# Graph attention's preparation in units of four tiles, its splitting on VectorE and ScalarE, early edge loads, and QKV norms in two groups

## The edit

The preparation handles units of four tiles. x is loaded in units into three slots; the statistics are followed by norms in five groups of units. Turned tiles go out in 128x512 copies, and Wh leaves PSUM two tiles at a time on ScalarE instead of VectorE. The second computation of s1 as rows is replaced by one transpose at the end. The maximum no longer follows the mean in VectorE's order; the mean is copied at the end. The multiplication of the 16 blocks moves from GpSimd to VectorE, and the blocks go through VectorE and ScalarE as a pipeline with three buffers. Five of the six edge buffers belong to both functions, and GpSimd starts their loads in the preparation. In `project_qkv` the norms are taken for the first four tiles and then for the other 28, and both normalisations run on ScalarE.

The diff, cut to its core:

```diff
 def graph_prepare(nc, io, keep):
+    UNITS = NT // TPC
+    SLOTS_X = 3
+    BLOCKS = 2 * NC
+    GROUPS = ((0, 1), (1, 3), (3, 5), (5, 7), (7, 8))
+    GROUP_AFTER = {0: 1, 2: 2, 4: 3, 6: 4}
...
         @block.sync
-            for q in range(4):
-                sp.dma_start(x[:, 8 * q:8 * q + 8, :], ...).then_inc(x_in[q], 16)
+            load_x(0)
...
+            for unit in range(1, UNITS):
+                load_x(unit)          # a unit over 2 waits for xn_done of the unit 3 before
...
+        @block.gpsimd
+            pool.memset(wh[:, :, :, D:DA], 1.0).then_inc(set_up, 1)
+            pool.wait_ge(x_in[2], 16)
+            for p in range(len(keep.edge)):
+                pool.dma_start(keep.edge[p][:], io["adj"][0 if p < 4 else 1, :, p % 4 * 8:p % 4 * 8 + 8, :]).then_inc(keep.adj_in[p], 16)
+            pool.wait_ge(max_done, 1)
+            pool.partition_all_reduce(ca[:], cm[:], P, bass.bass_isa.ReduceOp.max).then_inc(all_max, 1)
...
         @block.tensor
+            turn(0)
+            for unit in range(UNITS):
+                if unit + 1 < UNITS:
+                    turn(unit + 1)
+                if unit == 0:
+                    pe.wait_ge(wa_kept, 1)
+                pe.wait_ge(xt_kept, (unit + 1) * KC)
+                for pair in range(2):
...
                     for b in range(2):
+                        tok = slice((2 * pair + b) * P, (2 * pair + b + 1) * P)
+                        for k in range(KC):
+                            last = pe.matmul(ps_w[pair][:, b * 512:b * 512 + C + 2 * H], xt[unit % 2][:, k, tok], w[:, k, :],
+                                             start=k == 0, stop=k == KC - 1)
                     last.then_inc(wh_done, 1)
-                    pe.wait_ge(rows_kept, i * 2)
-                    for k in range(KC):
-                        last = pe.matmul(ps_r[b][0:H, 0:P], w[:, k, C + H:C + 2 * H], xt[:, b, k, :], start=k == 0, stop=k == KC - 1)
-                    last.then_inc(rows_done, 1)
+            pe.wait_ge(s1_ordered, 1)
+            pe.transpose(ps_r[:, 0:P], s1c.rearrange("p h t -> p (h t)"), ident[:]).then_inc(s1_turned, 1)
...
         @block.scalar
+            for unit in range(UNITS):
+                keep_turned(unit)
+                if unit in GROUP_AFTER:
+                    roots(GROUP_AFTER[unit])
+                if unit > 0:
+                    keep_rows(unit - 1)
+            keep_rows(UNITS - 1)
...
+            for i in range(BLOCKS + 1):
+                if i < BLOCKS:
+                    act.wait_ge(val_done, i + 1)
+                    act.activation(part(i)[:, :, 0:DA], val[:, i % 3], ACT.Copy).then_inc(hi_done, 1)
...
+                else:
+                    act.wait_ge(rest_done, i)
+                    act.activation(part(i - 1)[:, :, DA:2 * DA], val[:, (i - 1) % 3], ACT.Copy).then_inc(mid_done, 1)
-        @block.gpsimd
...
-                    pool.tensor_tensor(val[:, n % 2, e], wh[:, tiles, :, :].rearrange("p t h d -> p (t h) d"),
-                                       spread(f[:, tiles, :].rearrange("p t h -> p (t h)"), 2, DA), ALU.mult).then_inc(val_done, 1)
...
         @block.vector
+            stats(0)
+            scales(0)
+            normalise(0)
             dve.wait_ge(wa_done, 1)
             dve.tensor_copy(w[:, :, C:C + 2 * H], ps_m[:, 0:KC * 2 * H].rearrange("p (k c) -> p k c", k=KC)).then_inc(wa_kept, 1)
+            stats(1)
+            stats(2)
+            scales(1)
+            for unit in range(1, UNITS):
+                normalise(unit)
+                if unit + 2 < UNITS:
+                    stats(unit + 2)
+                if unit in GROUP_AFTER and unit > 0:
+                    scales(GROUP_AFTER[unit])
+
+            dve.wait_ge(s_kept, 2 * UNITS)
+            dve.tensor_reduce(cm[:], s2.rearrange("p t h -> p h t"), AX.X, ALU.max).then_inc(max_done, 1)
...
+            for i in range(BLOCKS + 2):
+                if i < BLOCKS:
...
+                    dve.tensor_tensor(val[:, i % 3], wh[:, tiles, :, :].rearrange("p t h d -> p (t h) d"),
+                                      spread((e2, f2)[e][:, tiles, :].rearrange("p t h -> p (t h)"), 2, DA), ALU.mult).then_inc(val_done, 1)
+                if 1 <= i <= BLOCKS:
+                    dve.wait_ge(hi_done, i)
+                    dve.tensor_tensor(val[:, (i - 1) % 3], val[:, (i - 1) % 3], part(i - 1)[:, :, 0:DA], ALU.subtract).then_inc(rest_done, 1)
+                if i >= 2:
+                    dve.wait_ge(mid_done, i - 1)
+                    dve.tensor_tensor(part(i - 2)[:, :, 2 * DA:3 * DA], val[:, (i - 2) % 3], part(i - 2)[:, :, DA:2 * DA], ALU.subtract).then_inc(lo_done, 1)
             dve.wait_ge(summed, 1)
             dve.tensor_copy(keep.mean[:], ps_m[:, 0:C]).then_inc(mean_kept, 1)
...
 def graph_attention(nc, io, keep):
-        edge = [m.sb(f"ga_edge{b}", [P, JP, CH], BF16) for b in range(RING)]
+        edge = keep.edge + [m.sb(f"ga_edge{b}", [P, JP, CH], BF16) for b in range(len(keep.edge), RING)]
...
-            for p in range(NC * PIECES):
+            for p in range(len(keep.edge), NC * PIECES):
...
 def project_qkv(nc, io, keep):
+        PIECES_X = ((0, TPC), (TPC, 12), (12, 20), (20, NT))
+        GROUPS = ((0, TPC), (TPC, NT))
...
         @block.scalar
+            def normalise(c):
+                for it in range(TPC):
+                    t = bass.ds(c * TPC + it, 1)
+                    act.activation(y[:, t, :], y[:, t, :], ACT.Identity, scale=rstd[:, t], bias=shift[:, t]).then_inc(y_done, 1)
+                for it in range(TPC):
+                    t = bass.ds(c * TPC + it, 1)
+                    act.wait_ge(y_done, c * TPC + (it + 1))
+                    act.activation(hn[:, it:it + 1, :], y[:, t, :], ACT.Copy, scale=rstd2[:, t]).then_inc(hn_done, 1)
...
             def chunk(c, b, pair, last):
+                if not last:
+                    act.wait_ge(turned, c + 1)
+                    normalise(c + 1)
...
+            roots(0)
+            normalise(0)
             high_part(0, 0)
+            roots(1)
             run(act, chunk)
...
         @block.vector
-            for t in range(NT):
-                if t % 8 == 0:
-                    dve.wait_ge(x1_in[t // 8], 16)
-                dve.bn_stats(st[:, t, :], y[:, t, :]).then_inc(stats_done, 1)
...
-            with dve.Fori(0, NT // 4) as i:
-                for b in range(4):
-                    t = i * 4 + b
-                    dve.tensor_scalar(y[:, bass.ds(t, 1), :], y[:, bass.ds(t, 1), :], mu[:, bass.ds(t, 1)], rstd[:, bass.ds(t, 1)],
-                                      ALU.subtract, ALU.mult).then_inc(y_done, 1)
...
+            for t in range(GROUPS[0][1]):
+                stats(t)
+            scales(0)
             dve.wait_ge(loaded, 16 * LOADS)
             dve.wait_ge(wh_done, 1)
             dve.tensor_tensor(wl[:], raw[:], wh[:].bitcast(F32), ALU.subtract).then_inc(wl_done, 1)
+            for t in range(GROUPS[0][1], NT // 2):
+                stats(t)
             low_part(0, 0)
+            for t in range(NT // 2, NT):
+                stats(t)
+            scales(1)
             run(dve, chunk)
```

More of the change, by code:

```diff
@@ L105, in spread, with inverse_root @@
     return ap.to_broadcast(shape)
-def inverse_root(chain, v, root, y, t, roots_out, n):
+def inverse_root(chain, v, root, y, t, roots_out, n, done=None):
     chain.eng.wait_ge(roots_out, n)
@@ L114, in inverse_root @@
     chain.step(chain.eng.tensor_scalar(t, t, -0.5, 1.5, ALU.mult, ALU.add))
-    chain.step(chain.eng.tensor_tensor(y, y, t, ALU.mult))
-def graph_prepare(nc, io, keep):
+    last = chain.eng.tensor_tensor(y, y, t, ALU.mult)
+    if done is None:
+        chain.step(last)
+    else:
+        last.then_inc(done, 1)
+def graph_prepare(nc, io, keep):
+    UNITS = NT // TPC
+    SLOTS_X = 3
+    BLOCKS = 2 * NC
+    BW = TPC * H * DA
+    GROUPS = ((0, 1), (1, 3), (3, 5), (5, 7), (7, 8))
+    GROUP_AFTER = {0: 1, 2: 2, 4: 3, 6: 4}
     with ExitStack() as ctx:
         m = Pool(nc, ctx)
-        x = m.sb("gp_x", [P, NT, C])
+        space = m.sb("gp_space", [P, 3 * BW])
+        x = space[:, 0:SLOTS_X * TPC * C].rearrange("p (s t f) -> p s t f", s=SLOTS_X, t=TPC)
+        val = space[:].rearrange("p (b n d) -> p b n d", b=3, d=DA)
         w = m.sb("gp_w", [P, KC, C + 2 * H])
-        w_t = m.sb("gp_wt", [D, H, C])
+        shared = m.sb("gp_shared", [P, H * C])
+        w_t = shared[0:D, :].rearrange("p (h f) -> p h f", h=H)
+        e2, f2, d2, u, u2, um = [shared[:, i * NT * H:(i + 1) * NT * H].rearrange("p (t h) -> p t h", h=H) for i in range(6)]
+        s1c = shared[:, 6 * NT * H:7 * NT * H].rearrange("p (h t) -> p h t", h=H)
+        rows = shared[:, 7 * NT * H:8 * NT * H]
         a_t = m.sb("gp_a", [D, 2 * H])
@@ L136, in graph_prepare @@
         rstd = m.sb("gp_rstd", [P, NT])
-        xn = m.sb("gp_xn", [P, 2, C])
-        xt = m.sb("gp_xt", [P, 2, KC, P])
+        xn = m.sb("gp_xn", [P, TPC, C])
+        xt = [m.sb(f"gp_xt{b}", [P, KC, CH]) for b in range(2)]
```

(138 more changed lines are left out.)

119 lines of the change are left out of this document (47 added, 72 removed).

## What the kernel has to compute

```python
# graph attention on layernorm(x)
Wh = jnp.einsum('nf,hfo->hno', x, W)                       # 4 heads of 64
s1 = jnp.einsum('hno,ho->hn', Wh, a1)
s2 = jnp.einsum('hno,ho->hn', Wh, a2)
e = jax.nn.leaky_relu(s1[:, :, None] + s2[:, None, :], 0.2)
e = jnp.where(adj[None, :, :] > 0, e, NEG_BIG)
att = jax.nn.softmax(e, axis=-1)
h_prime = jnp.einsum('hij,hjo->hio', att, Wh)
...
# the sequence part, on layernorm(x + graph attention)
h = _rmsnorm(x, ln1_w)
q, k, v = h @ wq.T, h @ wk.T, h @ wv.T
q = q * cos + _rotate_half(q) * sin
k = k * cos + _rotate_half(k) * sin
```

## Where the time went without the edit

| what | value |
|---|---|
| median of three runs | 2692.96 us |
| the profiled execution, its own time | 2693.41 us |
| its span in the trace | 2691.6 us |
| PE busy in the span | 2292.3 us (85%) |
| VectorE (DVE) busy | 2125.6 us (79%) |
| ScalarE (ACT) busy | 1889.9 us (70%) |
| GpSimd (POOL) busy | 450.7 us (17%) |
| granted PE clock, 40 to 120 us | 1.00 |
| granted PE clock, 160 to 200 us | 0.50 |
| PE busy between 120 and 200 us | 2.57 us |
| last VectorE split of the preparation starts | 195.34 us |
| first mask of the graph attention starts | 213.40 us |
| last VectorE work of the graph attention ends | 968.2 us |
| first QKV product starts | 1017.22 us |

### Profiler output for the unedited kernel

The page is one execution under the profiler, slowest core; times in us unless marked ns, Lnnn a source line. Parts: engine busy times, 40 slices in busy tenths (PEclk is TensorE's granted clock), DMA queues, the critical chain, the costliest instruction groups (busy, mean ns, idle before and its releaser), DMA issues. The chain is left out here.

```text
span 2691.6 us, 46915 instructions
## 1 busy us (share of the span) xinstructions
PE 2292.3 (85%) x17690; PEld 1943.8 (72%) x17690; DVE 2125.6 (79%) x3512; ACT 1889.9 (70%) x3303; POOL 450.7 (17%) x462
## 2 busy tenths in 40 slices
PE   5708999999999938689999999999965189999997
PEld 3407989989999927566666666666654189999997
DVE  3298999999999977678999888888746167777775
ACT  1248999999999912367888888888845156666665
POOL 0060000000000000010000000000104745554553
PEclk9958999999999968889999999999977599999999
DMA  2005331432342035753221212222021576666663
GB/s 72 1 8 118 82 76 39 92 72 50 70 92 45 17 101 141 185 137 86 73 78 59 81 41 81 81 81 81 22 88 68 156 226 208 208 208 206 206 206 95
DMA packets 109816, 271.74 MB, mean 101 GB/s; under 512 B 27732, under 2 KB 72660, under 8 KB 97812
## 3 DMA queue, kind: packets, MB, share of 16 engines
q0 software_dynamic: 33072, 153.41, 20.9%
q1 hardware_dynamic: 76520, 115.27, 14.1%
HBM read 218.66 MB, written 83.67 MB: 112 GB/s over the span
## 5 line engine op out<-in xcount | busy, mean ns | idle before, releaser
L503 ACT ACTIVATE ga_above<-ga_s1b,s 128x512 bf16<-128x512 f32 x1024 | 636.3, 708 | 47.2 <-DVE ga_pos L574 41.3
L480 PE MATMUL ga_acc<-ge,ga_pos 128*128 128x195 bf16 x4096 | 394.4, 250 | 110.1 <-DVE ga_pos L574 110.1
L1148 DVE TENSOR_REDUCE sa_mx<-sa_ps_n 128x1 f32<-128x512 f32 (+2 forms) x576 | 369.1, 645 | 106.5 <-PE sa_ps_n L1031 59.9
L480 PEld LDWEIGHTS ga_acc<-ge,ga_pos 128*128 128x128 bf16 x4096 | 353.7, 98 | 112.7 <-DVE ga_pos L574 112.1
L480 PE MATMUL ga_acc<-gf,ga_neg 128*128 128x195 bf16 x4096 | 391.6, 248 | 17.0 <-DVE ga_neg L580 16.7
L1132 ACT ACTIVATE sa_ps_s<-sa_ps_s 128x512 f32<-128x512 f32 (+1 forms) x576 | 316.4, 549 | 117.7 <-PE sa_ps_s L1052 94.3
L1171 DVE TENSOR_TENSOR sa_pl<-sa_ps_s,sa_ph 128x512 fp32r<-128x512 f32 (+1 forms) x576 | 364.9, 636 | 10.5 <-ACT sa_ph L1140 9.7
L480 PEld LDWEIGHTS ga_acc<-gf,ga_neg 128*128 128x128 bf16 x4096 | 345.7, 97 | 33.0 <-DVE ga_neg L580 29.4
L1140 ACT ACTIVATE sa_ph<-sa_ps_s 128x512 fp32r<-128x512 f32 (+1 forms) x576 | 323.2, 561 | 17.0
L574 DVE TENSOR_TENSOR ga_pos<-ga_above,ga_edge 128x2048 bf16<-128x2048 bf16 x256 | 310.3, 1212 | 13.6 <-ACT ga_above L503 12.9
L580 DVE TENSOR_TENSOR ga_neg<-ga_pos,ga_edge 128x2048 bf16<-128x2048 bf16 x256 | 310.2, 1212 | 0.0
(11 more groups left out here) (304 smaller groups left out, 4776.7 us busy)
## 6 DMA issues: line engine op xcount, KB each, us to landing
sorted_rows<-sa_zeros SPq DMA_DIRECT2D x16, 2120.0 KB, 7.6
ga_edge<-adj POOLq DMA_DIRECT2D x32, 1024.0 KB, 8.4
ga_s1b<-s_rows SPq DMA_DIRECT2D x32, 256.0 KB, 4.0
sa_qa<-q_high SPq DMA_DIRECT2D x64, 128.0 KB, 3.3
va<-pq_va SPq DMA_DIRECT2D x16, 260.0 KB, 5.5
gp_x<-x SPq DMA_DIRECT2D x4, 1024.0 KB, 9.8
ga_out<-x SPq DMA_DIRECT2D x8, 512.0 KB, 3.9
out<-ga_out SPq DMA_DIRECT2D x8, 512.0 KB, 2.9
```

The source lines that it names most:

```text
L480: last = pe.matmul(acc[h % 2][:, it * 512 + r * GW:it * 512 + (r + 1) * GW], mask[:, n % MASKS, j, it * P:(it + 1) * P], g[:, jt * H + h, ...
L503: last = act.activation(above[quad % ABOVES][:, j, :], s1b[:, h, :], ACT.Relu, bias=keep.s2[:, QUAD * n + j, h:h + 1])
L1148: dve.tensor_reduce(mx[n % 2][:, it, kc:kc + 1], ps_n[f % 2][:, 0:cols], AX.X, ALU.max).then_inc(part_max[f % 2], 1)
```

## Timing with the edit

The edit saved 3.2% of the run time.

The changed kernel takes 2605.99 us (median of four runs, 2604.19 to 2608.1) against 2692.53 us before (four runs). The ratio is 0.9679, with a 95% interval of 0.9666 to 0.9693: 86.5 us, 3.2%, faster. In the two profiled executions the spans are 2602.4 and 2691.6 us, 89.2 us apart.

What follows compares the result with a forecast made beforehand. Little was taken to run in parallel ahead of the graph attention, so time leaving that stretch leaves the end. Gains of 34, 14, 6, 3 and 8 make 65 us; with QKV's 15, 80 us: 2613 us, range 2598 to 2634.

Steps and rivals of the forecast that it cites:

- The loop of the units: Preparation's tile loop: first product at 24 us, eight units of 6.2 us on PE, end near 74 instead of 108.48; 34 us gained.
- a less extreme case: Preparation's loads: 5 MB of edges delay the units of x by some 10 us, giving 2623 us; no separate chance given.
- The mean: Preparation: the mean (14.08 us) no longer stands ahead of the maximum; 14 us gained.
- The split into bf16 parts: Preparation: VectorE multiplies instead of GpSimd, 6 us gained at the start; three 1.23 us operations a block, 3 gained in length.
- The edges: Graph attention's first mask: edges already in SBUF, so it waits only for ScalarE's first quad near 204; 8 us gained.
- QKV: QKV projection: one group of four tiles' norms ahead of the first product, which gains 23 us; about 15 remain at VectorE's rotation.
- The path to slower: Preparation: VectorE's blocks at contended cost (44 us) and PE at half clock (49 us), 2706 us; chance of slower 0.01.

## Afterwards

### Why the prediction was right

The forecast was 2613 us (2598 to 2634), 80 us faster; measured are 2605.99, 86.5 us faster. The total was near, in part by luck: the step for the loop was wrong by two errors that cancel. The main cause of the outcome is that the preparation, which ran almost wholly on the path, became 69 us shorter up to the first mask (213.40 to 144.18 us); the QKV norms gave 16 more. Of the 69 us, 33 came in the loop that normalises, turns and projects the tiles, 14 from the sum for the mean, which no longer stands ahead of the maximum, 6 at the start of the split into bf16 parts, 8 in the split and 7 between its end and the first mask.

- **The loop of the units, forecast 34 us gained, 33 measured** (its end moved from 108.5 to 75.1 us). It was put at eight units of 6.2 us on PE from 24 us on, end near 74. The start was right, near enough (23.07). The cost of a unit was too high: it came from the busy time per tile of ps_w and turning (1.14 and 0.40 us). Back to back the products take 3.73 us a unit, and turning about 1.05; the last units start 4.4 to 5.0 us apart. PE's work in the old loop looked dearer because other products stood between. Against that, PE stood 12.6 us, since VectorE waited 16.0 us for the load of the fourth unit of x, and the products of the next unit took 5.22 us. The prediction had this delay as a less extreme case, "some 10 us", 2623 us, and not in its sum. With the edge loads started only after x, and nothing else changed, the kernel took 2591.99 us: the delay costs 14.0 us, and without it the loop ended at 60.9 us, 13 ahead of the forecast.
- **What made the loop short.** Leaving out the second computation of the scores s1 (as rows, behind each tile's ps_w), which the prediction had only as its absence from the unit's cost, is the largest single part: putting it back, on the kernel whose edge loads start after x, cost 21.5 us (2613.44 against 2591.99). The first product starts 9.3 us earlier. With s1's rows put back and edges late, the loop from its first product to the start of the sum takes about 59 us (23 to 82.3), where before it took 76.1 (32.36 to 108.48). The traces show where most of these 17 us lay: in the old loop PE stood 14.2 us, 14 times about 1 us, until VectorE had normalised the next two tiles, a work that stood behind its copy of Wh out of PSUM; with s1's rows back in the new loop PE never waited for that behind the first product. No run tells apart the units of four from the copy's move to ScalarE.
- **The mean, forecast 14 us gained by taking its sum from ahead of the maximum.** Right: with the old order put back the maximum came 16.1 us later, 14.5 of it the sum and the copy, and the first mask 15.4 us later; the kernel took 17.2 us more, of which 1.8 are not explained.
- **The split into bf16 parts, forecast 6 us gained at its start and 3 in its length.** The start came 5.7 us nearer to the maximum (8.13 to 2.41 us). The duration was mis-sized: a block's three operations take 3.58 us, not 3.7, and the pipeline's filling cost nothing extra. From the first multiplication to the mean's copy are 57.1 us; 62 were forecast and 65.5 measured before, so 8 us were gained and not 3. With the multiplications back on GpSimd the split started 6.3 us later and took 66.7 us, since one subtraction in each block took 2.97 instead of 1.24 us; the kernel took 13.0 us more.
- **The edges, forecast 8 us gained at the first mask.** From the end of the split's last operation to the first mask it is 7.3 us less (9.5 against 16.8), so the term holds by itself; with no early load at all the kernel took 2598.52 us, 6.5 more than with the loads started after x. But it was only half of the account: the same loads cost 14.0 us in the loop, and so the kernel with no early load is 7.5 us faster than as changed. As placed, this part of the change is a loss.
- **QKV, forecast 15 us gained out of 23 for the first product.** Right: 22.3 and 16.3 in the traces. The other 28 tiles' statistics and chain came between as forecast. With the old projection put back the kernel took 20.7 us more, 16.3 of it at the first rotation. Normalising on ScalarE, 3 us a chunk in the forecast, took 3.67 and did not slow the chunks (99.1 us from first to last rotation, 99.6 before).
- **The path to slower** (VectorE at the contended cost, PE at half clock through all units) did not come about: VectorE's operations took 1.24 us, and the granted clock was 1.00 from 48 us to the end of the loop; in the loop's record it was 0.50 only around the stall.

The parts that were undone one at a time add up to 64.9 us (21.5 for s1, 17.2 for the mean, 13.0 for the multiplications, 20.7 for QKV, less 7.5 for the edges). The remaining 21.6 of the 86.5 are put down to the earlier start and to the units of four with Wh copied on ScalarE, which no run isolates. The sum is rough, since s1 was measured on the kernel with late edge loads: as changed, part of its products could have fallen into the stall.

### What to carry to other kernels

A load that is started early because its engine is free still competes with the loads that feed the present stage: look up how long those take while it runs, and start it when the last of them has landed, if the stage behind is long enough to cover it. On an engine's serial stretch, count products by their distance from start to start among the neighbours that they will have, not by busy time among the neighbours that they have now. And when a sum comes out right, check its terms: here a unit's cost that was too high hid a delay of 14 us that one changed wait takes away.

### What the runs showed of the hardware

Two loads side by side did not share the DMA engines by half, but packet for packet. While both moved, in the changed kernel, the DMA view counts (queue: packets, MB, share of the 16 engines), from 22 to 28 us and from 28 to 34 us:

```profile
q0 software_dynamic: 159, 1.17, 93.5%
q1 hardware_dynamic: 159, 0.16, 9.6%
```

```profile
q0 software_dynamic: 172, 1.17, 93.2%
q1 hardware_dynamic: 173, 0.18, 10.2%
```

GpSimd's queue (q0) and the SyncE queue (q1), which loads x, moved as many packets, but GpSimd's held 7 KB on the mean and those of x 1 KB. So x got one byte in eight. Its 512 packets a unit need about 18 to 19 us at that rate (an estimate from these two counts); the load of the fourth unit took 24.8 us, and from 10 to 16 us, though it was issued at 12.40, none of its packets moved. No load of x took over 5.6 us once the edges were out of the way. The page "DMA: Bandwidth & Descriptors" of the Trainium skill, section Queues, rings and completion order, says that each DMA engine takes turns between queues by whole packets. The trace agrees (159 against 159, 172 against 173).

The stall also cost clock. Each line below has a stretch and its length, the busy time (and count) of PE, PEld, VectorE, ScalarE and GpSimd, then the mean granted clock, the DMA share and GB/s. First the changed kernel, then the one with late edge loads:

```profile
24.00:40.00 16.00, 3.41 (x15) 2.56 (x14) 2.69 (x8) 1.74 (x5) 0.00 (x0) 0.72 1.02 230
40.00:56.00 16.00, 15.48 (x71) 13.12 (x72) 11.76 (x48) 7.03 (x18) 0.00 (x0) 0.85 0.40 108
```

```profile
24.00:40.00 16.00, 15.83 (x79) 13.32 (x78) 11.04 (x43) 7.75 (x21) 0.00 (x1) 1.00 0.39 113
40.00:56.00 16.00, 15.21 (x81) 12.69 (x80) 8.31 (x34) 8.22 (x22) 2.97 (x5) 1.00 0.94 187
```

In the changed kernel PE stood from 27.4 to 40.0 us; the granted clock was 0.50 (1.2 GHz) from 31.1 to 44.8 us and 1.00 (2.4 GHz) after it, and the next unit's products took 5.22 us instead of 3.73. In the second kernel, where PE never stood longer than 0.66 us in these stretches, it stayed at 1.00.

One line of such a view needs care. The first unit's products took 5.32 us in that kernel at a shown 1.00. But the trace's clock record begins only at 26.2 us there, and at 24.3 us in the changed kernel, where the same products took 4.34; ahead of its first record the view shows 1.00 for want of one. An estimate with half rate up to those moments gives both durations (5.3 and 4.3 us), and a unit's turnings ahead of them took 1.97 us, against 1.04 to 1.09 from 47.5 us on.
